# Selective scan inside a two-layer kernel: the softplus minimum moves from GpSimd to ScalarE

## What was changed

The minimum min(t, 1/64) is no longer taken by POOL from the finished exponential. ACT makes relu(|v| - ln 64) (`soft_cap`) and then exp(-that - ln 64) (`soft_low`), which is the same number. POOL loses one instruction per step; ACT gains two. relu(v) goes straight into the `delta` buffer of its step instead of a tile of its own, POOL adds onto it in place, and `take` now waits for the previous product (`log_low`) and for decays rather than for the previous `delta_ready`. On ACT the softplus operations are spread anew over n, and POOL's `soft_log` comes one n later.

```diff
                 def take(it, q, j):
                     s = at(it, q)
                     if j == 0 and later(s):
-                        act.wait_ge(delta_ready, s)
+                        act.wait_ge(log_low, s)
+                    if j == 0 and later(s, 2):
+                        act.wait_ge(decay_ready, s * N - N)
                     act.wait_ge(dt_done, s * NJ + j + 1)
                     act.activation(tail[:, j, :], pbank[:, 0:LINE], ACT.Abs)
-                    act.activation(relu[:, j, :], pbank[:, 0:LINE], ACT.Relu).then_inc(dt_taken, 1)
+                    act.activation(delta[q % 2][:, j, :], pbank[:, 0:LINE], ACT.Relu).then_inc(dt_taken, 1)
+
+                def soft_cap(it, q):
+                    act.wait_ge(dt_taken, (at(it, q) + 1) * NJ)
+                    if later(at(it, q)):
+                        act.wait_ge(delta_ready, at(it, q))
+                    act.activation(low[:, :, :], tail[:, :, :], ACT.Relu, bias=consts[:, 3:4]).then_inc(low_set, 1)
 
                 def soft_exp(it, q):
-                    act.wait_ge(dt_taken, (at(it, q) + 1) * NJ)
+                    act.wait_ge(low_set, at(it, q) + 1)
                     act.activation(tail[:, :, :], tail[:, :, :], ACT.Exp, scale=-1.0).then_inc(soft_ready, 1)
+
+                def soft_low(it, q):
+                    act.wait_ge(low_set, at(it, q) + 1)
+                    act.activation(low[:, :, :], low[:, :, :], ACT.Exp, scale=-1.0,
+                                   bias=consts[:, 3:4]).then_inc(low_ready, 1)
 ...
                 def step(it, q, last, before):
 ...
                         if one and n == 0:
+                            soft_exp(*one)
+                            soft_low(*one)
+                        if one and n == 1:
                             soft_high(*one)
-                            soft_ln(*one)
-                        if one and n == 1:
                             soft_quad(*one)
                         if one and n == 2:
-                            soft_full(*one)
+                            soft_ln(*one)
+                            soft_lead(*one)
                         if two and n == 3:
                             front(*two)
+                        if one and n == 3:
+                            soft_full(*one)
                         if two and n >= 5:
                             take(*two, n - 5)
                         if two and n == 7:
-                            soft_exp(*two)
+                            soft_cap(*two)
 ...
-                def soft_low(it, q):
-                    s = at(it, q)
-                    pool.wait_ge(soft_ready, 2 * s + 1)
-                    if later(s):
-                        pool.wait_ge(delta_ready, s)
-                    pool.sem_inc(pool_waited, 1)
-                    pool.tensor_scalar(low[:, :, :], tail[:, :, :], SPLIT, None, ALU.min).then_inc(low_ready, 1)
 ...
-                    pool.tensor_tensor(delta[q % 2][:, :, :], relu[:, :, :], low[:, :, :], ALU.add).then_inc(delta_ready, 1)
+                    pool.tensor_tensor(delta[q % 2][:, :, :], delta[q % 2][:, :, :], low[:, :, :], ALU.add).then_inc(delta_ready, 1)
 ...
                 def step(it, q, last, before):
                     one = ahead(it, q, 1, last)
-                    if one:
-                        soft_low(*one)
 ...
-                        if one and n == 1:
+                        if one and n == 2:
                             soft_log(*one)
```

More of the change, by code:

```diff
@@ L60 @@
 SPLIT = 1 / 64
+LOG_SPLIT = 4.1588830833596715
 C0, C1, C2 = 0.9999999708, -0.49996632, 0.327558
@@ L1313, in scan_phase @@
         ln_one = sb("ln_one", [128, 2])
-        consts = sb("consts", [128, 3])
-        relu = sb("relu", [128, NJ, LINE])
+        consts = sb("consts", [128, 4])
         dts = sb("dts", [XR + 1, LINE])
@@ L1386, in _ @@
                 dve.memset(consts[:, 1:2], C1 / (2 * C2 ** 0.5))
+                dve.memset(consts[:, 3:4], -LOG_SPLIT)
                 dve.memset(consts[:, 2:3], C0 - C1 * C1 / (4 * C2))
@@ L1423, in scan_phase @@
         sp_waited = sem("sp_waited")
-        pool_waited = sem("pool_waited")
+        low_set = sem("low_set")
         u_in = [sem(f"u_in{i}") for i in range(2)]
@@ L1622, in take @@
                     if j == 0 and later(s):
-                        act.wait_ge(delta_ready, s)
+                        act.wait_ge(log_low, s)
+                    if j == 0 and later(s, 2):
+                        act.wait_ge(decay_ready, s * N - N)
                     act.wait_ge(dt_done, s * NJ + j + 1)
                     act.activation(tail[:, j, :], pbank[:, 0:LINE], ACT.Abs)
-                    act.activation(relu[:, j, :], pbank[:, 0:LINE], ACT.Relu).then_inc(dt_taken, 1)
+                    act.activation(delta[q % 2][:, j, :], pbank[:, 0:LINE], ACT.Relu).then_inc(dt_taken, 1)
[4 more added lines that the diff above has]
+                    act.activation(low[:, :, :], tail[:, :, :], ACT.Relu, bias=consts[:, 3:4]).then_inc(low_set, 1)
                 def soft_exp(it, q):
-                    act.wait_ge(dt_taken, (at(it, q) + 1) * NJ)
+                    act.wait_ge(low_set, at(it, q) + 1)
                     act.activation(tail[:, :, :], tail[:, :, :], ACT.Exp, scale=-1.0).then_inc(soft_ready, 1)
+                def soft_low(it, q):
+                    act.wait_ge(low_set, at(it, q) + 1)
+                    act.activation(low[:, :, :], low[:, :, :], ACT.Exp, scale=-1.0,
+                                   bias=consts[:, 3:4]).then_inc(low_ready, 1)
                 def soft_high(it, q):
                     act.wait_ge(soft_ready, 2 * at(it, q) + 1)
+                    if later(at(it, q)):
+                        act.wait_ge(log_ready, at(it, q))
                     act.activation(high[:, :, :], tail[:, :, :], ACT.Relu, bias=consts[:, 0:1]).then_inc(high_ready, 1)
@@ L1641, in soft_quad, with soft_lead @@
                                    bias=consts[:, 1:2]).then_inc(quad_done, 1)
+                def soft_lead(it, q):
                     act.wait_ge(quad_done, at(it, q) + 1)
@@ L1695, in _ @@
                     take(0, 0, j)
+                soft_cap(0, 0)
                 soft_exp(0, 0)
+                soft_low(0, 0)
                 soft_high(0, 0)
+                soft_quad(0, 0)
                 soft_ln(0, 0)
-                soft_quad(0, 0)
+                soft_lead(0, 0)
                 soft_full(0, 0)
@@ L1707, in _ @@
                     take(0, 1, j)
-                soft_exp(0, 1)
+                soft_cap(0, 1)
                 def step(it, q, last, before):
@@ L1791, in delta_u @@
                     m.then_inc(du_ready, 1)
-                soft_low(0, 0)
                 soft_log(0, 0)
```

## What the kernel has to compute

```python
dts, Bsx, Csx = jnp.split(x_dbl, [R, R + N], axis=2)      # R = 12, N = 8
dts = jnp.einsum('bkrl,kdr->bkdl', dts, dt_projs_w)
delta = jax.nn.softplus(dts + delta_bias[None, :, :, None])
def step(h, inp):
    d, ut, bt, ct = inp
    h = jnp.exp(d[..., None] * A) * h + (d * ut)[..., None] * bt[:, :, None, :]
    y = jnp.einsum('bkdn,bkn->bkd', h, ct)
    return (h, y)
```

## The kernel as it stood

| | before |
|---|---|
| median of 3 runs (lowest to highest) | 22209.75 us (22198.17 to 22250.03) |
| profiled execution: own time / span | 22204.52 us / 22202.6 us |
| busy in the whole span | PE 86%, DVE 82%, POOL 65%, ACT 53% |
| busy in 2500 us of the scan (11000 to 13500 us) | PE 2144.22, DVE 2196.21, POOL 2202.20, ACT 1602.67 us |
| granted PE clock in that stretch | 0.89 |

### One profiled run, no edit

The page is one execution under the profiler, slowest core; times in us unless marked ns, Lnnn a source line. Parts: engine busy times, 40 slices in busy tenths (PEclk is TensorE's granted clock), DMA queues, the critical chain, the costliest instruction groups (busy, mean ns, idle before and its releaser), DMA issues. The chain is left out here.

```text
span 22202.6 us, 274668 instructions
## 1 busy us (share of the span) xinstructions
PE 19030.7 (86%) x79688; PEld 9345.4 (42%) x79688; DVE 18284.8 (82%) x22051; ACT 11845.6 (53%) x24441; POOL 14382.1 (65%) x6459
## 2 busy tenths in 40 slices
PE   3999999989878888888888888888888888888877
PEld 2666666656543333333333333333333333333355
DVE  6777777764789999997888888899899888888866
ACT  1333333322127777775666665666666566666633
POOL 1222222212119999997888888999999888888822
PEclk9999999989989899898888888888899888888899
DMA  5000000016662222224444343333233344443477
GB/s 117 25 25 27 27 27 27 27 48 195 178 153 78 71 79 78 79 75 85 89 85 92 79 95 86 85 95 97 82 95 96 80 90 91 83 92 79 86 205 208
DMA packets 1862678, 1946.47 MB, mean 88 GB/s; under 512 B 1378876, under 2 KB 1700478, under 8 KB 1811072
## 3 DMA queue, kind: packets, MB, share of 16 engines
q1 hardware_dynamic: 1836800, 1819.19, 34.3%
q0 software_dynamic: 24576, 113.27, 1.3%
HBM read 1412.67 MB, written 519.64 MB: 87 GB/s over the span
## 5 line engine op out<-in xcount | busy, mean ns | idle before, releaser
L1576 PE MATMUL ybank<-prod,ident 128*128 128x384 f32 x18432 | 8168.9, 580 | 769.3 <-DVE yt L1863 760.2
L1852 DVE TENSOR_TENSOR_SCAN state<-decay,carry,drive_b 128x1154 f32<-128x1154 f32 x3072 | 8036.6, 2616 | 596.2 <-DVE drive_b L1835 574.2
L1809 POOL TENSOR_TENSOR prod<-state,cb 128x1152 f32<-128x1152 f32 x3072 | 7642.8, 2494 | 1363.9 <-DVE state L1852 1315.2
L1576 PEld LDWEIGHTS ybank<-prod,ident 128*128 128x128 f32 x18432 | 3652.0, 215 | 5367.5 <-issue 2474.4
L1661 ACT ACTIVATE decay<-delta,a_neg 128x384 f32<-128x384 f32 x9216 | 4962.0, 603 | 32.1 <-POOL delta L1779 24.6
L1835 DVE TENSOR_TENSOR drive_b<-du,bbank 128x1155 f32<-128x1155 f32 x3072 | 4195.7, 1366 | 791.9 <-PE bbank L1567 165.6
L1567 PE MATMUL bbank<-crow,sel 16*128 16x384 f32 x6144 | 2997.9, 569 | 580.2 <-DVE drive_b L1835 550.3
L1671 ACT ACTIVATE du<-carry 128x2 f32<-128x2 f32 x3072 | 631.2, 205 | 3711.3 <-DVE drive_b L1835 3652.5
L343 POOL TENSOR_TENSOR a_centred<-a_xin,a_mean 96x3072 f32<-96x3072 f32 x48 | 322.4, 6717 | 3454.0 <-DMA a_xin<-x 3454.0
L1567 PEld LDWEIGHTS bbank<-crow,sel 16*128 16x128 f32 x6144 | 968.6, 197 | 2027.2 <-DVE drive_b L1835 1314.4
L1557 PE MATMUL pbank<-dts,dtw 25*128 25x384 f32 x2304 | 1141.0, 577 | 708.2 <-ACT relu L1626 683.6
(11 more groups left out here) (159 smaller groups left out, 25018.0 us busy)
## 6 DMA issues: line engine op xcount, KB each, us to landing
cb<-c_rows SPq DMA_DIRECT2D x768, 768.0 KB, 7.8
u<-xc SPq DMA_DIRECT2D x96, 2304.0 KB, 18.8
ysum<-yt SPq DMA_DIRECT2D x96, 2304.0 KB, 10.8
yt<-ysum SPq DMA_DIRECT2D x72, 2304.0 KB, 21.5
c_rows<-xf SPq DMA_DIRECT2D x144, 480.0 KB, 12.9
s_xt<-x SPq DMA_DIRECT2D x12, 4608.0 KB, 28.9
a_xin<-x SPq DMA_DIRECT2D x48, 1152.0 KB, 7.2
x<-a_xin SPq DMA_DIRECT2D x48, 1152.0 KB, 5.6
```

The source lines that it names most:

```text
L1576: mm = pe.matmul(ybank[:, j, 0:LINE], ident[:, :], prod[n % 4][:, j, :], start=n == 0, stop=n == N - 1)
L1809: pool.tensor_tensor(prod[n % 4][:, :, :], state[n % 4][:, :, 0:LINE], cb[q % 2][:, n:n + 1, :].broadcast_to([128, NJ, LINE]), ALU.mult).t ...
L1852: sc = dve.tensor_tensor_scan(out=h, data0=a, data1=d, initial=carry[:, n, first:first + 1], op0=ALU.mult, op1=ALU.add)
```

## Measured

Run time went up by 0.77%.

| | before | after |
|---|---|---|
| median (lowest to highest) | 22210.81 us (22198.17 to 22250.03) | 22383.99 us (22378.94 to 22405.54) |
| ratio, 95% interval | | 1.0077 (1.0059 to 1.0094): slower by 173 us |
| profiled execution: own time / span | 22204.52 / 22202.6 us | 22405.54 / 22403.7 us |
| mean granted PE clock of the span | 0.903 | 0.893 |
| busy over the span, PE / DVE / POOL / ACT | 19030.7 / 18284.8 / 14382.1 / 11845.6 us | 19606.3 / 18283.7 / 13186.3 / 12742.6 us |

The account below looks back on a forecast made before the run. The prediction took DVE to set the scan's pace, with POOL a follower. Only about an eighth of DVE's waits for PE, some 60 us, came off 22210, giving 22150 us, 8 times in 10 within 22000 to 22260.

Parts of the forecast that it names:

- What set the pace: In the scan, DVE sets the pace and POOL follows; most of the 1197.2 us taken off POOL becomes longer waiting.
- ACT's room: On ACT, two added passes per step, 2.5 us together, fit because ACT idled 4.24 us around the sums at n = 2.
- the way to a slower kernel that the forecast named: ACT's fuller slots at n = 1 to 3 delay start values 0.4 us per step: 22360 us; slower by over 0.3%, chance 0.12.
- The step that failed: At |v| on ACT: without the wait for delta, PE is held less and sums come sooner, some 60 us; PE's order, clock unchanged.
- an eighth of DVE's waits for PE: Share of DVE's 292.7 us wait for sums and 165.6 us for spread B rows expected back: some 60 us.

## Afterwards

### Why the prediction was wrong

The forecast was 22150 us, within 22000 to 22260; the changed kernel took 22384 us against 22211 before.

**What set the pace, right.** The forecast took DVE as the engine that sets the pace and POOL as its follower. The 1196 us taken off POOL turned into waiting: its idle time before the products rose from 1067.6 to 2077.9 us between 9200 and 20500 us. A minimum of the same size run again on POOL, over a tile that nothing reads, left the time at 22388 us.

**ACT's room, right.** Two more passes of some 1.2 us per step were expected to fit. In the place of a step where ACT had idled 4.24 us it still idled 3.64 us in a like step, and over the 11300 us from 9200 to 20500 us DVE's drive waited for ACT's start values 58.8 us before and 60.3 us after. So the way to a slower kernel that the forecast named, start values late by 0.4 us per step, did not happen. That this way was priced at 22360 us, close to what came, is luck: the loss has another cause.

**The step that failed.** The forecast said that, since |v| no longer waits for the previous delta, PE would be held up less and its sums would reach DVE sooner, an eighth of DVE's waits for PE or 60 us; and that the change leaves PE's order and clock alone. The first half is right: PE's hold behind ACT fell from 542.8 to 37.0 us between 9200 and 20500 us. What followed has the other sign. DVE's waits for PE's sums rose from 342.3 to 437.6 us and for its B rows from 165.6 to 262.9 us, 193 us together over the whole program, close to the 201 us by which the profiled span grew. PE's clock was not left alone: it was at the lower of its two levels (1.2 instead of 2.4 GHz) for 3821 instead of 3302 us of the scan. Nor did its work keep its order in time: step-size matmuls and B rows, which had overlapped for 830 us, overlapped for 363 us.

**The main cause.** The exchanged wait in `take`: |v| no longer waits for the previous delta. With PE's hold at n = 6 gone, part of its idling moved to the end of the step, and a low stretch of the clock moved with it, from n = 7, where DVE had what it needed, to n = 0 and 1 of the next step, where DVE waits for the B row and the last sums. In the two of the four scan directions whose lines are image columns, the lower level took 5.83 instead of 2.70 us of these two n, DVE waited for PE 1.0 us more per step, and they grew by 99 and 74 us. The two row directions grew by 12 and 6 us; there DVE had waited for sums only 0.35 us per step before the change, against 1.40 us in the column directions. Three runs show it. With that part of the change alone in the old kernel, the time was 22461 us, 233 us over the kernel before. With the old wait put back in the changed kernel, the column directions were at their old length (7448 us, against 7464 before and 7637 after), though the whole kernel still took 22356 us. With eight small matmuls per step that fill PE at the end and the start of a step, the changed kernel took 22213 us, and the lower level over n = 0 and 1 fell from 4.38 to 0.83 us per step of all four directions. The lost overlap on PE is not what cost the time, for with these matmuls there was even less of it.

**What stays open.** The two parts do not add up: the new order without the old wait is 0.77% slower than the kernel before, the new order with it 0.56%, the old order without it 0.98%. With the wait back in the new order, the row directions lost 116 us against the changed kernel, with more time at the lower level and 108 us more of DVE's waiting for B rows; what in the order does it was not tried. The filling matmuls are no clean measure of the clock's price either: in the kernel before they raised the clock as much (0.925) and cost 237 us, for there they came on top of PE's hold and B rows were late (DVE's waits for them went from 123.4 to 370.6 us). Nor is it settled how much of the hold must lie on PE and how much on ACT: holding PE alone, for 0.94 instead of 1.94 us, brought 64 of the 173 us back in the column directions, and the whole kernel still took 22367 us.

**The size.** The range, 22000 to 22260 us, counted DVE's waits for PE only as something that could shrink. These waits, 508 us over the whole program, could grow as well, and the lower clock level was there in the profile before: a granted clock of 0.88 in the column directions. (The forecast's eighth was taken of two numbers of different stretches, 292.7 us for sums between 9200 and 20500 us and 165.6 us for B rows over the whole program; that changes little.) A forecast that moves an engine's idle time has to ask where the low stretch of its clock will lie.

### What to carry to other kernels

Idle time that is taken from an engine off the critical path in one place can turn up in another. Here part of PE's did, a low stretch of its clock moved too, and what counted was which of its results was asked for at that moment. So read the granted clock by stretches of one step, not as a mean: 0.903 and 0.893 over the span hid a stretch that, in the step looked at, went from 0.87 to 0.53. An engine's busy time needs the same care: PE's rose by 576 us, of which some 145 us were slower matmuls and most of the rest matmuls that no longer overlapped. A few spare matmuls that nothing reads were worth 171 us in the changed kernel and cost 237 us in the kernel before, where PE was still held just ahead of them.

### What the runs showed of the hardware that was not expected

More PE work made the kernel faster: eight small matmuls in each of nearly all 384 steps, some 1.1 us for each four, raised the mean granted clock of the changed kernel from 0.893 to 0.925 and took 171 us off. And the clock's low stretches follow the kernel's own rhythm so closely that one semaphore wait of another engine moved one of them: in direction 1, 49 of 149 falls in the second half of n = 6 became none, with 49 of 180 in the second half of n = 7. The falls in the second half of n = 3, where PE waits for DVE to take the sums both before and after (2.12 and 2.17 us per step in the column directions), stayed (54 and 53). A matmul over 25 rows and one over 16 rows, into different PSUM tiles, ran side by side: in the kernel before both started at 12061.37 us, and the sum behind the pair's two passes started 0.84 us later, as it did behind a B row alone in the kernel after (0.83 us, 12019.74 to 12020.57).
